# First image's norm and first layer's weight preparation moved into the end of the mixer

### Which function is being tuned?

```python
y = jnp.swapaxes(ys, 0, 1) + u * D            # ys: the scan over 1024 places
y = y * jax.nn.silu(z)
return y @ out_proj_w.T                       # mixer's result, added to x
...
def _layernorm(x, axis=-1, eps=1e-5):
    m = jnp.mean(x, axis=axis, keepdims=True)
    v = jnp.var(x, axis=axis, keepdims=True)
    return (x - m) / jnp.sqrt(v + eps)
...
for g in range(NUM_GROUPS):                   # 5 groups of rows of W1 and of W2
    wg = W[g * gs:(g + 1) * gs]
    z = wg - wg.mean()
    Wb = Wb.at[g * gs:(g + 1) * gs].set(jnp.sign(z))      # its value in the forward pass
y = jnp.einsum('btc,oc->bto', x, Wb) + b
```

### Which lines change?

The loads of the first image and of W1 and W2 for the first feed-forward layer are issued in the mixer's last chunk, into memory that `w_in`, `xn` and `u0` have left (the tensors of the mixer are put in another order for it). The image's channel sum is taken on GpSimd at step 86; its mean, centring, square, variance and scaling, W1's five sums and means, and its five signs are put behind the scan's last step in the mixer's streams. The output projection of the last chunk is split anew: four of six inner tiles at steps 91, 82 and 84, the fifth at steps 92, 93 and 94, the last one after the scan. `layers` begins with `take_high` and `take_low`. The biases are still loaded there. Some semaphores are shared between the blocks; other edits only rename or merge semaphores. Cut to its core:

```diff
-LAST_OUT_AT, LAST_OUT_IN = 89, (BX, BY, BZ)
+LAST_OUT_IN, EARLY_OUT_AT, LATE_OUT_AT = (BX, BY, BZ), (91, 82, 84), (92, 93, 94)
+X_SUM_AT = 86
...
+class Lead:
+    def __init__(self, nc, ctx):
+        def sb(name, shape):
+            return ctx.enter_context(nc.sbuf_tensor(f"{name}_lead", shape, F32))
+
+        def sem(name):
+            return ctx.enter_context(nc.semaphore(f"{name}_lead"))
+
+        self.wsum, self.wmean = sb("wsum", [P, 2, GROUPS]), sb("wmean", [P, 2, GROUPS])
+        self.one, self.eps = sb("one", [P, 1]), sb("eps", [P, 1])
...
+        at = (nc.sbuf_base + 31) // 32 * 32
+        self.w1 = nc.alloc_sbuf_tensor_at("w1", [P, CT, HID], F32R, offset=at)
+        self.raw1 = nc.alloc_sbuf_tensor_at("raw1", [P, CT, HID], F32, offset=at)
+        at += CT * HID * 4
+        self.xn = nc.alloc_sbuf_tensor_at("xn_l", [P, CT, HW], F32, offset=at)
+        at += CT * HW * 4
+        self.w2 = nc.alloc_sbuf_tensor_at("w2", [P, MT, DM], F32R, offset=at)
+        self.raw2 = nc.alloc_sbuf_tensor_at("raw2", [P, MT, DM], F32, offset=at)
...
+        xn = sb("xn", [P, 2, CT, T])
+        u = [sb("u0", [P, KT, T])]
+        acc = sb("acc", [P, 3, T])
+        u.append(sb("u1", [P, KT, T]))
...
+        late_y = state[:, (STEPS - 2) % BANKS]
+        norm_bank = [state[:, (STEPS - BANKS + h) % BANKS] for h in range(2)]
+        total_bank = state[:, (STEPS - 1) % BANKS]
+        xs, ln = rl[:, 0:2], rl[:, 2:4]
...
+            sp.wait_ge(z_full, KT * NCHUNK)
+            sp.wait_ge(x_stored, 32)
+            group = HID // GROUPS
+            for h in range(2):
+                sp.dma_start(lead.xn[:, :, h * T:(h + 1) * T], X1V[0, :, :, h * T:(h + 1) * T]).then_inc(lead.x_first[h], 16)
+            for q in range(GROUPS):
+                cols = slice(q * group, (q + 1) * group)
+                sp.dma_start(lead.raw1[:, :, cols], W1T.rearrange("(t p) n -> p t n", p=P)[:, :, cols]).then_inc(lead.w1_in[q], 16)
+            sp.wait_ge(out_full, CT * (NCHUNK - 1))
+            cols = slice(0, GROUPS * (DM // GROUPS))
+            sp.dma_start(lead.raw2[:, :, cols], W2T.rearrange("(t p) n -> p t n", p=P)[:, :, cols]).then_inc(lead.w2_in, 16)
             store(B - 1, 1)
...
+                    if k == 0 and m == 2 and banks != OUT_IN:
+                        pe.wait_ge(u_copied, KT * (c + 1))
...
+            def bank_free(q):
+                if q % NS in POOL_N:
+                    pe.wait_ge(scan_done, STEPS * (NCHUNK - 1) + q + 1)
+                else:
+                    pe.wait_ge(mult_done, by_vector(NCHUNK - 1, q))
+
+            def lead_mean(h):
+                bank_free(STEPS - BANKS + h)
+                pe.wait_ge(lead.x_summed, 2)
+                mm(norm_bank[h], mean, xs[:, h], start=True, stop=True).then_inc(lead.mean_full, 1)
+
+            def lead_var(h):
+                pe.wait_ge(lead.squared, h + 1)
+                for t in range(CT):
+                    last = mm(norm_bank[h], mean, c_rep[:, CT * h + t], start=t == 0, stop=t == CT - 1)
+                last.then_inc(lead.var_full, 1)
+
+            def lead_total():
+                pe.wait_ge(lead.summed, GROUPS)
+                bank_free(STEPS - 1)
+                mm(total_bank[:, 0:GROUPS], lead.one[:, 0:1].broadcast_to([P, P]), lead.wsum[:, 0], start=True,
+                   stop=True).then_inc(lead.sums_full, GROUPS)
+
             def turn_y(c, h, k):
                 more = not isinstance(c, int) or c < NCHUNK - 1
-                y = pg[Y_IN[k]]
+                y = pg[Y_IN[k]] if more or k < KT - 1 else late_y
...
-                    pe.wait_ge(u_copied, KT * (c + 1) + 1 if more else KT * (c + 1))
-                mm(y[:], diag_d[:, k], u[:, h, k], start=True, stop=False, skip_group_check=True)
+                    if more:
+                        pe.wait_ge(u_copied, KT * (c + 1) + 1)
+                    else:
+                        bank_free(STEPS - 2)
...
-                        if q == LAST_OUT_AT:
-                            out_proj(c, h, 0, range(KT - 1), LAST_OUT_IN)
-                        if q == LAST_OUT_AT + 1:
-                            out_proj(c, h, 1, range(KT - 1), LAST_OUT_IN)
+                        for m in range(CT):
+                            if q == EARLY_OUT_AT[m]:
+                                pe.wait_ge(gated, KT * c + KT - 2)
+                                out_proj(c, h, m, range(KT - 2), LAST_OUT_IN)
+                            if q == LATE_OUT_AT[m]:
+                                pe.wait_ge(gated, KT * c + KT - 1)
+                                out_proj(c, h, m, (KT - 2,), LAST_OUT_IN)
...
+            lead_mean(0)
+            lead_mean(1)
             turn_y(NCHUNK - 1, 1, KT - 1)
-            out_proj(NCHUNK - 1, 1, 2, (), LAST_OUT_IN)
-            out_proj(NCHUNK - 1, 1, 0, (KT - 1,), LAST_OUT_IN)
-            out_proj(NCHUNK - 1, 1, 1, (KT - 1,), LAST_OUT_IN)
-            out_proj(NCHUNK - 1, 1, 2, range(KT), LAST_OUT_IN)
+            lead_var(0)
+            for m in range(CT):
+                out_proj(NCHUNK - 1, 1, m, (KT - 1,), LAST_OUT_IN)
+            lead_var(1)
+            lead_total()
...
+            def lead_square(h):
+                act.wait_ge(lead.centered, h + 1)
+                act.wait_ge(mult_done, by_vector(NCHUNK - 1, STEPS - 1))
+                act.wait_ge(pool_mult_done, by_pool(NCHUNK - 1, STEPS - 1))
+                af(c_rep[:, CT * h:CT * (h + 1)], lead.xn[:, :, h * T:(h + 1) * T], ACT.Square).then_inc(lead.squared, 1)
+
+            def lead_rstd(h):
+                act.wait_ge(lead.var_full, h + 1)
+                af(ln[:, h], norm_bank[h], ACT.Ln, bias=lead.eps[:, 0:1]).then_inc(lead.ln_read, 1)
+                act.wait_ge(lead.ln_read, h + 1)
+                af(norm_bank[h], ln[:, h], ACT.Exp, scale=-0.5).then_inc(lead.rstd_done, 1)
+
+            def lead_sign(q):
+                cols = slice(q * (HID // GROUPS), (q + 1) * (HID // GROUPS))
+                act.wait_ge(lead.means_done, GROUPS)
+                af(lead.w1[:, :, cols], lead.raw1[:, :, cols], ACT.Sign, bias=lead.wmean[:, 0, q:q + 1]).then_inc(lead.signed1, 1)
...
+            lead_square(0)
+            lead_square(1)
+            lead_rstd(0)
+            lead_rstd(1)
+            for q in range(GROUPS):
+                lead_sign(q)
...
+            def sum_x():
+                pool.wait_ge(lead.x_first[0], 16)
+                pool.wait_ge(lead.x_first[1], 16)
+                pool.wait_ge(dt_done, KT * NCHUNK)
+                by_half = "p (h s) -> p h s"
+                tt(xs, lead.xn[:, 0].rearrange(by_half, h=2), lead.xn[:, 1].rearrange(by_half, h=2), ALU.add).then_inc(lead.x_summed, 1)
+                pool.wait_ge(lead.x_summed, 1)
+                tt(xs, xs, lead.xn[:, 2].rearrange(by_half, h=2), ALU.add).then_inc(lead.x_summed, 1)
...
+                    if not after and q == X_SUM_AT:
+                        sum_x()
...
+                y = late_y if isinstance(c, int) and KT * c + k == KT * NCHUNK - 1 else pg[Y_IN[k]][:]
+                v.tensor_tensor(u[h][:, k], y, gate[:, k % 2], ALU.mult).then_inc(gated, 1)
+
+            def lead_center(h):
+                dve.wait_ge(lead.mean_full, h + 1)
+                a = lead.xn[:, :, h * T:(h + 1) * T]
+                v.tensor_tensor(a, a, norm_bank[h].unsqueeze(1).broadcast_to([P, CT, T]), ALU.subtract).then_inc(lead.centered, 1)
+
+            def lead_scale(h):
+                dve.wait_ge(lead.rstd_done, h + 1)
+                dve.wait_ge(lead.squared, h + 1)
+                a = lead.xn[:, :, h * T:(h + 1) * T]
+                v.tensor_tensor(a, a, norm_bank[h].unsqueeze(1).broadcast_to([P, CT, T]), ALU.mult).then_inc(lead.normed, 1)
+
+            def lead_sum(q):
+                dve.wait_ge(lead.w1_in[q], 16)
+                cols = slice(q * (HID // GROUPS), (q + 1) * (HID // GROUPS))
+                v.tensor_reduce(lead.wsum[:, 0, q:q + 1], lead.raw1[:, :, cols], AX.XY, ALU.add).then_inc(lead.summed, 1)
+
+            def lead_means():
+                dve.wait_ge(lead.sums_full, GROUPS)
+                v.tensor_scalar(lead.wmean[:, 0], total_bank[:, 0:GROUPS], -1.0 / (HID // GROUPS * DM), None,
+                                ALU.mult).then_inc(lead.means_done, GROUPS)
...
+            lead_center(0)
+            lead_center(1)
             gated_y(NCHUNK - 1, 1, KT - 1)
+            for q in range(GROUPS):
+                lead_sum(q)
             for m in range(CT):
                 residual(NCHUNK - 1, m, LAST_OUT_IN)
+            lead_scale(0)
+            lead_means()
+            lead_scale(1)
...
-            for h in range(HALVES):
-                sp.dma_start(xn[:, :, half(h)], X[0, :, :, half(h)]).then_inc(x_first[h], 16)
-                load_w1(0, h)
-            for q in range(HALVES, GROUPS):
-                load_w1(0, q)
             for layer in range(2):
```

(118 more changed lines are left out.)

8 lines of the change are left out of this document (removed).

### What does the profiler show before the change?

The page is one execution under the profiler, slowest core; times in us unless marked ns, Lnnn a source line. Parts: engine busy times, 40 slices in busy tenths (PEclk is TensorE's granted clock), DMA queues, the critical chain, the costliest instruction groups (busy, mean ns, idle before and its releaser), DMA issues. The chain is left out here.

```text
span 3815.0 us, 54011 instructions
## 1 busy us (share of the span) xinstructions
PE 3341.4 (88%) x16114; PEld 2311.3 (61%) x16114; DVE 3396.9 (89%) x3630; ACT 2522.6 (66%) x4515; POOL 2574.2 (67%) x2041
## 2 busy tenths in 40 slices
PE   6988988898988889898988888898768999889998
PEld 3565655555566555556655655565546777556776
DVE  3999998998999999999989998999966888886886
ACT  5867685676668677767867685677535564785553
POOL 3898897988898888979888987989931110562110
PEclk7999999999999999999999999999999999999999
DMA  3020211202020211202020211202030113551102
GB/s 135 10 97 19 91 65 40 87 18 88 18 95 18 96 40 64 88 18 87 18 95 12 100 44 61 87 18 79 17 108 17 52 66 113 204 215 50 67 35 84
DMA packets 81625, 259.11 MB, mean 68 GB/s; under 512 B 15212, under 2 KB 24044, under 8 KB 73092
## 3 DMA queue, kind: packets, MB, share of 16 engines
q1 hardware_dynamic: 80516, 254.04, 18.6%
q10 hardware_dynamic: 768, 1.05, 0.1%
HBM read 213.12 MB, written 41.95 MB: 67 GB/s over the span
## 5 line engine op out<-in xcount | busy, mean ns | idle before, releaser
L791 POOL TENSOR_TENSOR slot<-dtu,b_rep 128x512 f32<-128x512 f32 x1152 | 1459.6, 1283 | 283.7 <-PE ysum L386 282.6
L643 ACT ACTIVATE state<-dt,aneg 128x512 f32<-128x512 f32 x1152 | 780.5, 688 | 376.0 <-DVE slot L889 348.3
L386 PE MATMUL ysum<-ident,slot 128*128 128x128 f32 x6144 | 865.0, 285 | 146.7 <-DVE slot L889 120.5
L386 PEld LDWEIGHTS ysum<-ident,slot 128*128 128x128 f32 x6144 | 732.4, 147 | 408.0 <-issue 200.4
L801 POOL TENSOR_TENSOR slot<-slot,c_rep 128x512 f32<-128x512 f32 x576 | 738.5, 1282 | 65.7 <-ACT carry L652 43.8
L889 DVE TENSOR_TENSOR slot<-state,c_rep 128x512 f32<-128x512 f32 x960 | 639.9, 668 | 0.0
L471 PE MATMUL state<-diag_b,dtu_t 128*128 128x128 f32 x3072 | 451.1, 293 | 144.7 <-ACT carry L652 112.5
L471 PEld LDWEIGHTS state<-diag_b,dtu_t 128*128 128x128 f32 x3072 | 400.4, 203 | 176.6 <-ACT carry L652 119.1
L881 DVE TENSOR_TENSOR_SCAN state<-state,carry,slot 128x512 f32<-128x512 f32 x336 | 427.5, 1272 | 14.5 <-issue 7.7
L881 DVE TENSOR_TENSOR_SCAN state<-state,slot 128x512 f32<-128x512 f32 x336 | 408.3, 1215 | 12.6 <-ACT state L643 10.4
L881 DVE TENSOR_TENSOR_SCAN slot<-state,carry,slot 128x512 f32<-128x512 f32 x240 | 303.7, 1266 | 26.2 <-issue 10.1
(11 more groups left out here) (238 smaller groups left out, 5862.0 us busy)
## 6 DMA issues: line engine op xcount, KB each, us to landing
c_rep<-rows_of_b_and_c SPq DMA_DIRECT2D x64, 1024.0 KB, 5.1
b_rep<-rows_of_b_and_c SPq DMA_DIRECT2D x64, 768.0 KB, 5.8
xres_l<-between_layers SPq DMA_DIRECT2D x18, 1536.0 KB, 10.1
xn_l<-between_layers SPq DMA_DIRECT2D x13, 1536.0 KB, 6.6
between_layers<-y SPq DMA_DIRECT2D x10, 1536.0 KB, 6.4
xn<-in_x SPq DMA_DIRECT2D x16, 768.0 KB, 4.5
xres<-in_x SPq DMA_DIRECT2D x16, 768.0 KB, 4.5
between_layers<-xres SPq DMA_DIRECT2D x16, 768.0 KB, 3.5
```

The lines of the kernel that those rows point to most:

```text
L386: last = mm(ysum[:, cols], slot[:, (NS * k + n) % SLOTS, cols], ident[:], start=first and j == 0, stop=final, is_transpose=True, skip_grou ...
L643: af(state[:, (NS * k + n) % BANKS], dt[:, k], ACT.Exp, scale=aneg[:, k, n:n + 1]).then_inc(exp_done, 1)
L791: tt(slot[:, q % SLOTS], dtu[:, k % 2], b_rep[:, b_row(n)], ALU.mult).then_inc(dbu_done, 1)
```

### How fast was the old version?

| | before |
|---|---|
| median of three runs | 3817.02 us |
| the profiled execution's own time | 3816.83 us |
| its span | 3815.0 us |
| TensorE busy | 3341.4 us (88%) |
| VectorE busy | 3396.9 us (89%) |
| ScalarE busy | 2522.6 us (66%) |
| GpSimd busy | 2574.2 us (67%) |
| granted TensorE clock, mean over the span | 0.951 of full speed |

### Faster or slower?

About level: a run takes 0.35% less time than it did.

The changed kernel takes 3804.65 us (median of eight runs, 3799.61 to 3809.48) where the kernel before takes 3817.06 us (eight runs, 3814.34 to 3821.46). The ratio is 0.9965 with a 95% interval of 0.9954 to 0.9976: 9 to 18 us faster, 12.4 us by the medians.

What follows compares the result with a forecast made beforehand. A serial chain from the scan's last step through mixer tail and `layers`' load, norm and split sets the end. First up product 18.5 us earlier, plus 2.5, less 2: net about 19 us, so 3798 us, between 3791 and 3806.

Steps and rivals of the forecast that it cites:

- The main cause of the gain: Start of `layers`: moving loads, norm, W1's sums and signs out of the serial chain leaves only two splits, 3.5 us.
- The earlier end of the scan: Mixer's last chunk: projections of steps 89 and 90 come after the drive they held up; scan ends 2.5 us earlier.
- The longer tail: Mixer's end: added centrings, sums and signs put the block's end 21 us behind the scan's last step, where it was 14.5.
- The sum: Scan's end to first up product: 2802.4 + 21 + 3.5, about 2827, 18.5 us earlier; net gain about 19 us.
- Behind the first up product: In `layers`: W2's sums run during the up products, worth about 2.5 us; 2 us taken back for biases.
- W2's sums: Behind the first up product: they ended a wait for totals, can now run during up products, worth about 2.5 us.
- late biases: Behind the first up product: biases are needed soon after their loads are issued; 2 us taken back.

### Why was the prediction right in time and wrong in a step?

**The main cause of the gain: right.** The step was that the serial chain at the start of the layers (load, norm, split of the first image) sets the end, and that taking load, norm, W1's sums and signs out of it leaves the two splits. From the start of the layers to the first up product it was 26.0 us before and 3.4 us after; 3.5 were forecast. These 22.6 us are the main cause of the measured gain; the mixer's tail, which took in the work, grew by 8.9 us. With the loads alone moved the stretch was 21.1 us, and the kernel took 3810.48 us, 6.5 us less than before (3.1 to 10.3). So the loads are 4.9 of the 22.6 us; that the arithmetic is the rest follows by subtraction.

**The earlier end of the scan: right, a little small.** The step was that the output projections at steps 89 and 90 held up a drive, and that the scan would end 2.5 us earlier. The wait of 3.60 us is gone. Counted from a mark that both kernels have, ScalarE's table load ahead of the last gates, the scan ends at 33.5 us, where it was 37.2: 3.7 us earlier.

**The longer tail: mis-sized by 2.5 us.** It was put at 21 us from the scan's end to the end of the block, and measured 23.5 (14.6 before). The sum took VectorE's work one after the other and started it as the scan ends; in the trace VectorE first waits 5.66 us for the image's mean, because TensorE still has projections and sums in its queue. With four of those products left out the wait was 4.07 us and the tail 1.6 us shorter, so that much at least hangs on the queue. With the new split alone in the old kernel the same queue gave back part of the 3.7 us: the layers started 2.3 us earlier, and the kernel took 3811.36 us, 5.3 us less than before (1.5 to 8.8).

**Behind the first up product: sizes off, in both directions.** The step gave 2.5 us for W2's sums and took 2 us back for late biases. From the first up product to the one behind W2's signs it was 20.0 us before and 16.1 after, so 3.9 us were won, and no bias was waited for: ScalarE read the first product at 2837.70, as it was done. Then TensorE, which had stood 3.2 us for those signs, ran at the lower of its two clocks (granted 0.66 of 2.4 GHz on the mean from 2851 to 2856 us, that is mostly at 1.2 GHz; 1.00 in the 13 us from 2866 that answer to it before), and 1.6 us of the lead was lost: it was 14.65 us at the product behind the signs and 13.06 three pairs of products later (2856.62 against 2869.68), and stayed so to the end (12.9 us by the spans).

**What the sum did not have: a loss in the mixer's loop.** The forecast gain was 19 us; the time moved by 12.4. That it still came out inside 3791 to 3806 us, by 1.4 us, is the width of the range and no merit of the sum. The step that failed is an unspoken one: that nothing in front of the last chunk changes. The change puts two GpSimd fills of constants in front of the mixer's loop, and with them the loop's six jumps back are dearer, by 1.1 us each on the mean: the six stretches that hold a jump (each from one table load of ScalarE to the next) take 519.8 to 521.3 us together in four kernels with two more instructions there, 511.1 to 516.2 us in six without, while all else in the loop differs by 0.9 us on the mean, with overlap. It was shown both ways. Two fills that nothing reads, put into the old kernel, made it slower, 3822.58 us (ratio 1.0012, 1.0004 to 1.0021); the small tensor they fill may also move others in memory, but the changed kernel's new order of tensors alone cost the old kernel nothing (ratio 1.0001, 0.9992 to 1.0010). With the two fills put behind the loop the six stretches of the changed kernel fell back to 514.8 us and it took 3799.52 us, 17.6 us less than before (12.6 to 22.1), near the 3798 forecast. By the times alone this second step is not clear of noise: the changed kernel's own gain is 13.4 us by its ratio (9.2 to 17.6). Scatter of single runs it is not either: the changed mixer by itself was 14.3 us longer than the old one, where its tail explains 5.2.

**Luck in the forecast of 19 us.** In the two traces, from the last gates on, the lead grows by 19.7 us (13.06, and the 6.66 by which the changed kernel was late there): 22.6 us at the start of the layers, less 8.9 of longer tail, with 3.7 of earlier scan and 2.3 behind the first up product. That this is so near to 19 is partly luck: the tail was 2.5 us too short in the sum, the scan's earlier end 1.2 us too small, and what lies behind the first up product was put at 0.5 us and gave 2.3.

**What GpSimd waits for.** Behind its jump back GpSimd pauses a second time in all 60 recorded stretches, and one packet of instructions, 8.2 KB, moves in each pause. In the kernels with the old front this pause stands just behind the first drive of the new pass; with two more instructions in front it stands two instructions earlier, ahead of the drive, which then waits 0.8 to 3.75 us in all 24 stretches. So the fills shift the code in front of the pause by their own number. The Trainium skill, in "Runtime: NRT & Kernel Launch", section "Instruction fetch mechanics", says that an engine's code comes in blocks of 16 KiB over a DMA queue of its own, and that a taken jump to a block that isn't held must wait for it. This case's profile agrees with the size in one of its two queues of instructions, which moved 150 packets and 2.46 MB, 16.4 KB each; the other moved 191 packets and 1.56 MB, 8.2 KB each, and the packets in GpSimd's pauses are of this one. That the place of the pause is the border of a block is inferred. How the pause lengthens the stretch is open: 0.9 of the 1.1 us stand in TensorE's own jump back, which starts at the same time in both groups (33.9 us into the stretch) and after which TensorE resumes later (38.4 and 39.4 us), although TensorE's instructions up to there are the same in number.

### What carries over to other kernels?

Compare two traces first where nothing was changed: a difference there may be a cost of the change too, if it stands in every trace of the one program and in none of the other. One pair of traces is not enough for that: of the 6.8 us lost in the loop here, 2.9 lay where ten kernels show no clear difference. Instructions put in front of a loop shift the loop's code; here two of them put a pause for code ahead of an engine's first work behind the jump instead of behind it. Other numbers of instructions were not tried, so whether a fill in front costs or gains is to be measured in each kernel. In this case the start of the work moved behind the scan was set by what still lay in the queue of TensorE, not by the scan's end; look for that queue before adding up the moved work.

### What did the runs show of the hardware?

Two GpSimd instructions, executed once at the start, made a kernel of 3817 us slower by 4.6 us (1.5 to 8.0), through six jumps of a loop whose own instructions were the same. The jump itself costs more than that: the stretch in which the loop is entered takes 76.9 to 77.9 us in ten kernels, a stretch with a jump back and nearly the same counts of instructions 84.5 to 88.1. GpSimd's next record comes 2.6 to 5.4 us behind its jump, TensorE's 3.5 to 6.4 us behind its own. No run here leaves the jump out, so what unrolling would gain is not shown.
